# A decoder layer on eight cores: products whose activation's lo part comes last behind its own wait, and half of the query rotation on GpSimd

## The chip, the cores and the metric

The kernel runs on the eight cores of one Trainium2 chip. Each core takes one of the eight sequences of the batch (128 rows of 512 values), all weights, and computes its own result; the cores don't talk to each other. The time is the device time of the slowest core in microseconds. Five engines are programmed: TensorE (PE, with PEld for its weight loads), VectorE (DVE), ScalarE (ACT), GpSimd (POOL) and SyncE (SP), which issues every DMA.

## The reference

One layer, all of it in fp32: a norm and self attention with 32 query heads, 8 key heads and rotary positions; a norm and cross attention of 32 heads of 128 over 256 keys (128 of the context, 128 of the sequence itself); a norm and a feed-forward block with a router; then a last norm with gamma and beta.

```
q = q * cos + rotate_half(q) * sin;  k = k * cos + rotate_half(k) * sin
x = x + softmax(q k' / 4 + causal) v @ Wo            # self attention, 16 wide heads
x = x + softmax(q k' / sqrt(128)) v @ Wo             # cross attention, 32 heads of 128
h = relu(norm(x) @ up_w) ** 2
y = h @ down_w + (sum of the 2 largest logits) * (norm(x) @ fc1_w @ expert_w) @ fc2_w
out = norm(y) * gamma + beta + x
```

## The kernel before

Every engine's program is written out by hand, and every dependence is a semaphore: `a_...` is counted up by ScalarE, `v_...` by VectorE, `g_...` by GpSimd, `pe_...` by TensorE, `ld_...` by a DMA. An engine works strictly in the order of its own list, so an instruction that waits holds back all behind it.

**Hi and lo.** Most products are made from three passes. An fp32 operand is split into a hi part of type fp32r and the rest, the lo part. The hi part of an activation is written by ScalarE from the PSUM bank that holds the turned activation (L778), and the lo part after it by VectorE as bank minus hi (L978). The hi part of a weight tile (128x512) is written by ScalarE, the lo part by GpSimd (L344) or VectorE (L978). `split3` then issues hi x hi (L272), activation hi x weight lo (L273) and activation lo x weight hi (L274), for one chunk of 128 rows after another. `weight_product` waits for each weight tile's lo part (`lo_done`); for the activation its callers wait ahead of the first pass for the VectorE count (`v_xT`, `v_O`, `v_PT`, `v_hT`, `v_moeT`), that is for the lo part.

**Tables.** Which engine splits which weight tile, and where in its list, stands in the tables `EARLY_*`, `ACT_STEP`, `DVE_STEP`, `POOL_STEP` and `*_LATE`: (chunk, tile) pairs, where chunk q3 is the query weights of step 3, o1 the output weights of step 1, dn1 the second half of the down weights. A table's row for step u has its parts at fixed places of the step (behind the probabilities, behind the queries).

**Self attention's front.** VectorE does the norm's statistics, TensorE turns the centred rows (L381), then multiplies with the key weights (L433) and the query weights (L442; two halves of 16 heads, `self_queries`, in fp32). Ahead of all that, `warm_up` issues products of zeros that nobody reads (L407). VectorE rotates the keys, then both halves of the queries (L1029 to L1054), and splits them into `q_stack`; TensorE turns the stacks, ScalarE and VectorE copy them to `QTs`, and the scores of the 8 key heads follow (`self_scores`, L484 and L492). Head group j then goes through `self_max` (VectorE), `self_probs` (four exponentials on ScalarE, L846), `self_sum` (VectorE), `self_turn`, a hi copy, a lo subtraction and `self_values`.

**Cross attention** has 8 steps u of 4 heads each. Per step TensorE's list is: scores of two pairs p, queries of the next step, outputs of earlier steps, the turned probabilities of the two pairs (`turn_probs`, L632), queries turned, queries again, values (`values`). Between scores and turned probabilities lie VectorE's maxima (L1152), ScalarE's exponentials (L911) and VectorE's normalisation (L1168, L1170). The last step has `last_values` and `last_output` in halves.

**Feed-forward.** `fc` and `up` products on the turned, centred rows (`xTh`, `xTl`), then `turn_hidden`, `down` (two halves n, two sides) and `f2`. At the end of GpSimd's list `xb` (x plus beta) is made (L373).

## Time and profile before

| | us |
|---|---|
| median of 3 runs (163.99 to 164.23) | 164.08 |
| profiled execution, its own time | 162.55 |
| its span on the slowest core (core 2) | 159.6 |
| spans of the eight cores | 158.1 to 159.6 |

The profiled execution's own time is 2.95 us above its span and 1.53 us below the median. All statements on stretches refer to core 2 unless a core is named. A row of the timeline gives start, length, engine, line, operation, what is written and read, the shape, how many instructions are merged in it, and in brackets the engine's idle time ahead of it with what ended it. Matmul lengths overlap each other, so the pace of TensorE is the distance of starts.

### The profile page before, as it was taken

What the parts mean: (1) busy time and instruction counts of PE and PEld (TensorE: products, weight loads), DVE (VectorE), ACT (ScalarE), POOL (GpSimd) and SP (SyncE); (2) the same over time, 40 slices, a digit from 0 to 9 for tenths busy, and PEclk for the clock granted to TensorE, in tenths of its full rate; (3) what the DMA queues carried; (4) which work ended last, traced back from release to release, by engine and by line L of the source; (5) the groups of instructions that cost most, each with busy time, mean ns of one, the idle gap of its engine ahead of it and who ended that gap; (6) DMA issues with size and microseconds to landing.
All of it is one profiled execution on the core that took longest, in us unless ns stands there. A gap on an engine that the chain in (4) does not pass through costs nothing.

```text
span 159.6 us, 2408 instructions; the slowest of 8 cores (158.1 to 159.6 us)
## 1 busy us (share of the span) xinstructions
PE 146.2 (92%) x800; PEld 120.7 (76%) x800; DVE 113.7 (71%) x212; ACT 112.9 (71%) x269; POOL 93.1 (58%) x87
## 2 busy tenths in 40 slices
PE   7889969999999988898999999999999999899770
PEld 5568868867788867786888888888888587779670
DVE  3435999972531497948988778787788986877724
ACT  4115998879874477699999899898999851776100
POOL 7413499908599992932466562656626773986301
PEclk9999999999999999999999999999999999999997
DMA  5899999981004269995077392864809980000001
GB/s 134 220 372 331 343 339 212 196 304 64 0 4 162 101 224 255 302 312 226 2 220 306 111 318 103 281 244 126 332 8 320 302 301 1 4 0 0 0 0 66
DMA packets 5051, 28.50 MB, mean 179 GB/s; under 512 B 560, under 2 KB 816, under 8 KB 2096
## 3 DMA queue, kind: packets, MB, share of 16 engines
q1 hardware_dynamic: 5040, 28.36, 55.2%
q8 instruction: 6, 0.10, 0.3%
q14 instruction: 5, 0.04, 0.1%
HBM read 28.10 MB, written 0.26 MB: 178 GB/s over the span
## 4 chain that ended last, share of the span: by engine, by line
PE 66%; DVE 18%; ACT 7%; DMA 5%; issue 2%; SPq 0%; DVEq 0%
PE bank L272 17%; PE bank L274 16%; PE bank L273 16%; PE bank L381 6%; DMA raw<-w_sq_dram 5%; DVE lo_w L978 4%; PE bank L442 4%; PE bank L632 4%; DVE x_p L1170 2%; DVE x_nb L1152 2%; PE bank L556 2%; ACT hi_w L778 2%; DVE PTl L978 1%; ACT x_p L911 1%; ACT PTh L778 1%
## 5 line engine op out<-in xcount | busy, mean ns | idle before, releaser
L344 POOL TENSOR_TENSOR lo_w<-raw,hi_w 128x512 fp32r<-128x512 f32 (+1 forms) x60 | 79.5, 1351 | 44.7 <-ACT hi_w L778 22.2
L778 ACT ACTIVATE hi_w<-raw 128x512 fp32r<-128x512 f32 (+1 forms) x86 | 48.2, 635 | 0.0
L978 DVE TENSOR_TENSOR lo_w<-raw,hi_w 128x512 fp32r<-128x512 f32 x32 | 26.2, 854 | 0.3 <-ACT hi_w L778 0.2
L272 PE MATMUL bank<-hi_w,xTh 128*128 128x512 f32 (+1 forms) x52 | 21.0, 403 | 0.7 <-DVE xTl L978 0.7
L274 PE MATMUL bank<-hi_w,xTl 128*128 128x512 f32 (+1 forms) x52 | 20.1, 386 | 0.0
L273 PE MATMUL bank<-lo_w,xTh 128*128 128x512 f32 (+1 forms) x52 | 20.0, 384 | 0.0
L911 ACT ACTIVATE x_p<-bank,x_nb 128x256 f32<-128x256 f32 x32 | 14.8, 473 | 4.5 <-DVE x_nb L1152 4.5
L978 DVE TENSOR_TENSOR PTl<-bank,PTh 128x512 fp32r<-128x512 f32 x16 | 10.8, 688 | 6.4 <-ACT PTh L778 6.4
L1152 DVE TENSOR_REDUCE x_nb<-bank 128x2 f32<-128x512 f32 x16 | 11.0, 690 | 5.6 <-PE bank L274 5.5
L272 PE MATMUL bank<-hi_w,OTh 128*128 128x512 f32 (+1 forms) x36 | 14.3, 398 | 0.6 <-DVE OTl L978 0.5
L1170 DVE TENSOR_TENSOR x_p<-x_p,x_rec 128x512 f32<-128x512 f32 x16 | 13.0, 810 | 0.6
L273 PE MATMUL bank<-lo_w,OTh 128*128 128x512 f32 (+1 forms) x36 | 13.3, 370 | 0.0
L274 PE MATMUL bank<-hi_w,OTl 128*128 128x512 f32 (+1 forms) x36 | 13.3, 369 | 0.0
L778 ACT ACTIVATE PTh<-bank 128x512 fp32r<-128x512 f32 x16 | 9.3, 606 | 3.2 <-PE bank L632 3.2
L272 PEld LDWEIGHTS bank<-hi_w,xTh 128*128 128x128 f32 x52 | 9.8, 188 | 2.2 <-DVE xTl L978 0.9
L274 PEld LDWEIGHTS bank<-hi_w,xTl 128*128 128x128 f32 x52 | 9.8, 188 | 2.0
L632 PE MATMUL bank<-ident,x_p 128*128 128x128 f32 x64 | 9.6, 275 | 1.4 <-DVE x_p L1170 1.4
L273 PEld LDWEIGHTS bank<-lo_w,xTh 128*128 128x128 f32 x52 | 9.8, 189 | 1.3
L632 PEld LDWEIGHTS bank<-ident,x_p 128*128 128x128 f32 x64 | 7.5, 141 | 4.1 <-DVE x_p L1170 2.9
L846 ACT ACTIVATE s_p<-bank,s_nb 128x128 f32<-128x128 f32 x32 | 9.5, 373 | 1.2 <-DVE s_sum L1076 1.0
L321 POOL TENSOR_TENSOR rstd<-var_eps,half 128x1 f32<-128x1 f32 x4 | 2.2, 559 | 13.1 <-DVE var_eps L1002 13.1
L273 PE MATMUL bank<-KTl,QTh 128*128 128x256 f32 x32 | 9.0, 282 | 0.0
(165 smaller groups left out, 340.4 us busy)
## 6 DMA issues: line engine op xcount, KB each, us to landing
raw<-w_q_dram SPq DMA_DIRECT2D x8, 1024.0 KB, 11.8
raw<-w_o_dram SPq DMA_DIRECT2D x8, 1024.0 KB, 9.0
raw<-w_up_dram SPq DMA_DIRECT2D x2, 1024.0 KB, 8.0
raw<-w_dn_dram SPq DMA_DIRECT2D x2, 1024.0 KB, 7.6
raw<-w_sq_dram SPq DMA_DIRECT2D x2, 512.0 KB, 8.1
raw<-w_xk_dram SPq DMA_DIRECT2D x1, 1024.0 KB, 10.9
raw<-w_xv_dram SPq DMA_DIRECT2D x1, 1024.0 KB, 13.0
raw<-w_so_dram SPq DMA_DIRECT2D x1, 1024.0 KB, 15.2
```

Of the source, the lines that this page charges most:

```text
L272: pe.matmul(dst, lh, rh, start=start, stop=False)
L273: pe.matmul(dst, lh, rl, start=False, stop=False)
L274: return pe.matmul(dst, ll, rh, start=False, stop=stop)
L344: gp.tensor_tensor(lo_w[s][:, tile(c, t)], raw[s][:, tile(c, t)], f32(hi_w[s][:, tile(c, t)]), ALU.subtract).then_inc(g_wlo, 1)
L381: op = pe.transpose(dst[:, n * P:(n + 1) * P], src[:, n * P:(n + 1) * P], ident[:])
L632: op = pe.transpose(bank[4 + p][:, (2 * c + h) * P:(2 * c + h + 1) * P], x_p[:, k % 4, h, c * P:(c + 1) * P], ident[:])
L778: return act.activation(dst, src, ACT.Copy, scale=scale)
L846: op = act.activation(s_p[:, j % 2, c, :], bank[SCORES[j % 3]][:, c * P:(c + 1) * P], ACT.Exp, bias=s_nb[:, h:h + 1], scale=1.0, accum_out ...
L911: op = act.activation(x_p[:, k % 4, h, :], bank[2 + p][:, h * KEYS:(h + 1) * KEYS], ACT.Exp, bias=x_nb[:, k % 4, h:h + 1], scale=1.0, accu ...
L978: return dve.tensor_tensor(dst, src, f32(hi_part), ALU.subtract)
L1152: dve.tensor_reduce(x_nb[:, k % 4, :], bank[2 + p][:].rearrange("p (h k) -> p h k", h=2), AX.X, ALU.max, negate=True).then_inc(v_max, 1)
L1170: dve.tensor_tensor(x_p[:, k % 4, :, :], x_p[:, k % 4, :, :], x_rec[:, k % 4, :].unsqueeze(2).to_broadcast([P, 2, KEYS]), ALU.mult).then_i ...
```

## The change

1. **Passes reordered.** `weight_product` gets an argument `ll_done`. For all chunks it first issues hi x hi and hi x weight lo; then it waits for `ll_done`, and only then issues the passes with the activation's lo part. The callers now wait ahead of the first pass for the ScalarE count (`a_xT`, `a_O`, `a_hT`, `a_moeT`), and the VectorE count is `ll_done`. `values`, `last_values`, `self_values` and the first scores of a step get the same by hand. The number of matmuls in these products is unchanged.
2. **Self attention's front.** `warm_up` has 10 products in place of 8, and 4 more are put between the key product and the query product. Both key stacks are turned ahead of the second query half. ScalarE copies the second half of the queries out of PSUM, GpSimd rotates it and makes its lo part, ScalarE its two hi copies. Its turned stacks move into the loop over j (at j = 1 and j = 2), and the scores of group 2 to its front. ScalarE sums the first of each group's four exponentials by `accum_out`, VectorE the other three. `cTh`/`cTl` and the hi tiles of xk move back.
3. **Tiles moved.** The lo tiles q3 1,3 leave VectorE's step 0; it does q3 2,3 behind the probabilities of step 1. ScalarE's hi tiles o1 2,3 move from ahead of step 1's hi probabilities to behind its queries. GpSimd waits for `v_norm` 2 ahead of the lo tiles o0 2,3. In the feed-forward block VectorE's lo tile dn1 3 goes to GpSimd, and f2 1 behind both lo parts of the activations; GpSimd's `xb` waits for `v_moeT`.
4. In the last step `output(6, ...)` is cut as (0,1,2) and (3) around the first `turn_probs`, in place of (0,1), (2), (3). `latents_keys` writes bank 3 in place of 6.

```
-EARLY_POOL = [tiles("xk") + tiles("xv") + tiles("q0"), tiles("q1") + tiles("q2") + tiles("o0")]
+EARLY_POOL = [tiles("xk", 2, 3) + tiles("xk", 0, 1) + tiles("xv") + tiles("q0"), tiles("q1") + tiles("q2") + tiles("o0", 0, 1),
+              tiles("o0", 2, 3)]
...
+ACT_STEP += [[tiles("o1", 0), tiles("o1", 1), tiles("o1", 2, 3) + tiles("q4")]]
...
-DVE_STEP = [[[], tiles("q3", 1, 3)], [[], tiles("o1", 2, 3)]]
+DVE_STEP = [[[], []], [tiles("q3", 2, 3), tiles("o1", 2, 3)]]
...
-POOL_STEP = [[[], tiles("q3", 0, 2)], [[], tiles("o1", 0, 1)]]
+POOL_STEP = [[[], tiles("q3", 0, 1)], [[], tiles("o1", 0, 1)]]
...
+            gp.wait_ge(a_q1, 1)
+            for n in range(2):
...
+                gp.tensor_tensor(b3[:, :, n * HD:(n + 1) * HD], q3[:, :, (1 - n) * HD:(2 - n) * HD], sin3,
+                                 ALU.mult).then_inc(g_rope, 1)
+            gp.wait_ge(g_rope, 2)
+            gp.tensor_tensor(q3, q3, rope_n[:, 2 * SD:3 * SD].unsqueeze(1).to_broadcast([P, SH // 2, SD]),
+                             ALU.mult).then_inc(g_rope, 1)
+            gp.wait_ge(g_rope, 3)
+            gp.tensor_tensor(r3, q3, b3, ALU.add).then_inc(g_qrot, 1)
...
             weights_lo(EARLY_POOL[1])
+            gp.wait_ge(v_norm, 2)
+            weights_lo(EARLY_POOL[2])
...
-                    op = split3(pe, dst, l, r, hi_w[s][:, cols], lo_w[s][:, cols], start and n == 0,
-                                stop and n == len(firsts) - 1)
+                    pe.matmul(dst, l, hi_w[s][:, cols], start=start and n == 0, stop=False)
+                    pe.matmul(dst, l, lo_w[s][:, cols], start=False, stop=False)
+                if ll_done:
+                    pe.wait_ge(*ll_done)
+                for n, (l, first) in enumerate(zip(ll, firsts)):
+                    op = pe.matmul(dst, l, hi_w[s][:, first:first + width], start=False, stop=stop and n == len(firsts) - 1)
...
             def values(u):
-                pe.wait_ge(v_PT, 2 * u + 2)
+                pe.wait_ge(a_PT, 2 * u + 2)
...
             self_probs(0)
-            queries_turned(1)
+            act.wait_ge(g_qrot, 1)
+            copy(stack4[:, SH // 2:, 0:3:2, :],
+                 q_rot3[:, SH // 2:, :].unsqueeze(2).to_broadcast([P, SH // 2, 2, SD])).then_inc(a_qst, 1)
...
-            weights_split(DVE_LATE[3])
             hidden_lo(1)
             dve.wait_ge(a_moeT, 1)
             lo(moeTl[:], bank[4][:, LAT:2 * LAT].rearrange("p (k n) -> p k n", n=P), moeTh[:]).then_inc(v_moeT, 1)
+            weights_split(DVE_LATE[3])
```

TensorE's order in self attention's front, from the first warm-up to the first scores; `raw1` holds the query weights, `s_PTl` the zeros. Before:

```order
L407 MATMUL bank7<-s_PTl_118 128x512 x8
L381 MATMUL bank0<-ident_86,xn_71 128x128 x2
L381 MATMUL bank4<-ident_86,xn_71 128x128 x2
L433 MATMUL bank2<-raw0_50,xT_f_72 128x128 x4
L442 MATMUL bank1<-raw1_53,xT_f_72 128x256 x4
L442 MATMUL bank5<-raw1_53,xT_f_72 128x256 x2
L381 MATMUL bank2<-ident_86,k_stack_113 128x128 x4
L442 MATMUL bank5<-raw1_53,xT_f_72 128x256 x2
L381 MATMUL bank0<-ident_86,q_stack_112 128x128 x4
L381 MATMUL bank6<-ident_86,q_stack_112 128x128 x4
L381 MATMUL bank1<-ident_86,k_stack_113 128x128 x4
L484 MATMUL bank3<-mask_r_89,ident_r_87 128x512
```

And now:

```order
L431 MATMUL bank7<-s_PTl_118 128x512 x10
L401 MATMUL bank0<-ident_86,xn_71 128x128 x2
L401 MATMUL bank4<-ident_86,xn_71 128x128 x2
L457 MATMUL bank2<-raw0_50,xT_f_72 128x128 x4
L431 MATMUL bank7<-s_PTl_118 128x512 x4
L466 MATMUL bank3<-raw1_53,xT_f_72 128x256 x4
L401 MATMUL bank2<-ident_86,k_stack_113 128x128 x4
L401 MATMUL bank1<-ident_86,k_stack_113 128x128 x4
L466 MATMUL bank5<-raw1_53,xT_f_72 128x256 x4
L401 MATMUL bank0<-ident_86,q_stack_112 128x128 x4
L401 MATMUL bank6<-ident_86,q_stack_112 128x128 x4
L498 MATMUL bank3<-mask_r_89,ident_r_87 128x512
```

The four warm-up products stand ahead of the first query half, the second key stack has moved ahead of the second query half, and only the first two query stacks are left ahead of the scores.

VectorE's list in the feed-forward block, from the scaled expert output `moe` to the first statistics of the last norm; `lo_w4` is dn1, `lo_w5` is f2. Before:

```order
L1253 TENSOR_SCALAR moe_135<-bank5,route_105 128x256
L978 TENSOR_TENSOR lo_w4_61<-raw4_62,hi_w4_63 128x512
L978 TENSOR_TENSOR lo_w5_64<-raw5_65,hi_w5_66 128x512
L978 TENSOR_TENSOR hTl_142<-bank6,hTh_141 128x512
L978 TENSOR_TENSOR moeTl_138<-bank4,moeTh_137 128x256
```

And now:

```order
L1279 TENSOR_SCALAR moe_135<-bank5,route_105 128x256
L1011 TENSOR_TENSOR hTl_142<-bank6,hTh_141 128x512
L1011 TENSOR_TENSOR moeTl_138<-bank4,moeTh_137 128x256
L1011 TENSOR_TENSOR lo_w5_64<-raw5_65,hi_w5_66 128x512
```

The tile of dn1 is gone from this list, and that of f2 stands behind the two lo parts.

## Rows read from the trace of the kernel before

**Rows 1.** The page, busy time (share of the span) and count of each engine.

```profile
PE 146.2 (92%) x800; PEld 120.7 (76%) x800; DVE 113.7 (71%) x212; ACT 112.9 (71%) x269; POOL 93.1 (58%) x87
```

**Rows 2.** Stretch: us, busy PE, PEld, DVE, ACT, POOL; granted clock, DMA share, GB/s.

```profile
58.00:75.00 17.00, 14.96 (x82) 11.75 (x81) 13.78 (x20) 13.39 (x32) 7.78 (x7) 1.00 0.94 293
75.00:123.00 48.00, 48.00 (x273) 40.88 (x272) 39.82 (x71) 44.75 (x107) 26.09 (x21) 1.00 0.56 192
```

**Rows 3.** Timeline of TensorE on core 2, from the first warm-up to the first scores.

```profile
1.04 3.78 PE L407 MATMUL bank<-s_PTl 128*128 128x512 f32 x8 [1.04 <-DVE s_PTl L1012]
...
6.67 2.05 PE L433 MATMUL bank<-raw,xT_f 128*128 128x128 f32 x8
9.31 5.13 PE L442 MATMUL bank<-raw,xT_f 128*128 128x256 f32 x12 [0.59 <-DMA raw<-w_sq_dram]
...
17.12 0.40 PE L492 MATMUL bank<-Kbd,QTs 128*128 128x256 f32 x2
```

**Rows 4.** Timeline of core 0, the query product and what ran beside it.

```profile
9.52 2.86 PE L442 MATMUL bank<-raw,xT_f 128*128 128x256 f32 x12 [1.60 <-DMA raw<-w_sq_dram]
...
12.78 1.27 POOL L349 TENSOR_TENSOR cTl<-cT,cTh 128x512 fp32r<-128x512 f32 x1 [3.74 <-ACT cTh L778]
12.87 1.32 DVE L1057 CAST q_stack<-q_rot 128x256 fp32r<-128x256 f32 x1
```

**Rows 5.** Timeline of core 5, the same query product.

```profile
8.55 3.50 PE L442 MATMUL bank<-raw,xT_f 128*128 128x256 f32 x12
```

**Rows 6.** Timeline of core 2: first query half, first exponentials, a copy of VectorE beside GpSimd.

```profile
13.13 0.42 DVE L1029 TENSOR_TENSOR rope_a<-bank,rope_n 128x256 f32<-128x256 f32 x1 [2.51 <-PE bank L442]
...
14.77 0.42 DVE L978 TENSOR_TENSOR q_stack<-q_rot,q_stack 128x256 fp32r<-128x256 f32 x1
...
18.11 2.51 POOL L344 TENSOR_TENSOR lo_w<-raw,hi_w 128x512 fp32r<-128x512 f32 x2 [4.02 <-ACT hi_w L778]
...
18.48 1.14 ACT L846 ACTIVATE s_p<-bank,s_nb 128x128 f32<-128x128 f32 x4
...
20.16 0.67 DVE L1085 CAST Kbd<-bank 64x512 fp32r<-64x512 f32 x1
```

**Rows 7.** Timeline of core 2, steps 0 and 1 of cross attention.

```profile
44.30 15.48 POOL L344 TENSOR_TENSOR lo_w<-raw,hi_w 128x512 fp32r<-128x512 f32 x12
...
58.71 0.66 PE L632 MATMUL bank<-ident,x_p 128*128 128x128 f32 x4
...
58.77 1.57 DVE L1170 TENSOR_TENSOR x_p<-x_p,x_rec 128x512 f32<-128x512 f32 x1
...
60.39 0.65 PE L632 MATMUL bank<-ident,x_p 128*128 128x128 f32 x4 [1.02 <-DVE x_p L1170]
...
63.24 3.08 DVE L978 TENSOR_TENSOR lo_w<-raw,hi_w 128x512 fp32r<-128x512 f32 x2 [0.23 <-ACT hi_w L778]
...
67.57 0.50 PE L272 MATMUL bank<-hi_w,OTh 128*128 128x512 f32 x1 [0.49 <-DVE OTl L978]
...
68.22 0.69 DVE L1170 TENSOR_TENSOR x_p<-x_p,x_rec 128x512 f32<-128x512 f32 x1
...
73.17 0.50 PE L272 MATMUL bank<-PTh,Vh 128*128 128x512 f32 x1 [0.53 <-DVE PTl L978]
```

**Rows 8.** Timeline of core 2, last step of cross attention to `fc`.

```profile
127.33 0.66 PE L632 MATMUL bank<-ident,x_p 128*128 128x128 f32 x4 [0.35 <-DVE x_p L1170]
...
133.38 1.55 PE L407 MATMUL bank<-mask_r 128*128 128x512 f32 x6
...
136.61 0.39 PE L272 MATMUL bank<-hi_w,xTh 128*128 128x264 f32 x1 [0.67 <-DVE xTl L978]
```

**Rows 9.** Timeline of core 2, ahead of the last `down` products.

```profile
146.52 3.04 DVE L978 TENSOR_TENSOR lo_w<-raw,hi_w 128x512 fp32r<-128x512 f32 x2
...
147.45 0.60 ACT L778 ACTIVATE hTh<-bank 128x512 fp32r<-128x512 f32 x1 [0.98 <-PE bank L381]
...
150.22 0.39 PE L272 MATMUL bank<-hi_w,hTh 128*128 128x256 f32 x1 [1.17 <-DVE hTl L978]
```

More of the change, by code:

```diff
@@ L268, in lo_done @@
             return {"pool": g_wlo, "dve": v_wlo}[engine], count
-        def split3(pe, dst, lh, ll, rh, rl, start, stop):
-            pe.matmul(dst, lh, rh, start=start, stop=False)
-            pe.matmul(dst, lh, rl, start=False, stop=False)
-            return pe.matmul(dst, ll, rh, start=False, stop=stop)
         block = stack.enter_context(nc.Block())
@@ L382, in turn, with weight_product @@
                 op.then_inc(done, 1)
-            def weight_product(dst, lh, ll, c, firsts, start, stop, width=D):
+            def weight_product(dst, lh, ll, c, firsts, start, stop, width=D, ll_done=None):
                 s = slot(c)
-                for n, (l, r, first) in enumerate(zip(lh, ll, firsts)):
+                for n, (l, first) in enumerate(zip(lh, firsts)):
                     unit = WIDTH.get(c, D)
@@ L422, in _ @@
             pe.wait_ge(v_const, 1)
-            warm_up(8, bank[7], zeros_r)
+            warm_up(10, bank[7], zeros_r)
             pe.wait_ge(g_const, 4)
@@ L582, in latents_keys @@
             def latents_keys(kcs):
-                op = weight_product(bank[6][:], [xTh[:, kc, :] for kc in kcs], [xTl[:, kc, :] for kc in kcs], "xk",
-                                    [kc * D for kc in kcs], kcs[0] == 0, kcs[-1] == KC - 1)
+                pe.wait_ge(a_xT, 3 + kcs[0] // 2)
+                op = weight_product(bank[3][:], [xTh[:, kc, :] for kc in kcs], [xTl[:, kc, :] for kc in kcs], "xk",
+                                    [kc * D for kc in kcs], kcs[0] == 0, kcs[-1] == KC - 1, ll_done=(v_xT, 1 + kcs[0] // 2))
                 if kcs[-1] == KC - 1:
@@ L619, in scores @@
                 for h in range(2):
-                    op = split3(pe, bank[2 + p][:, h * KEYS:(h + 1) * KEYS], QTh[:, 2 * p + h, :], QTl[:, 2 * p + h, :],
-                                KTh[:, g, :], KTl[:, g, :], True, True)
+                    dst = bank[2 + p][:, h * KEYS:(h + 1) * KEYS]
+                    pe.matmul(dst, QTh[:, 2 * p + h, :], KTh[:, g, :], start=True, stop=False)
+                    pe.matmul(dst, QTh[:, 2 * p + h, :], KTl[:, g, :], start=False, stop=False)
+                    if p == 0 and h == 0:
+                        pe.wait_ge(v_qT, u + 1)
+                    op = pe.matmul(dst, QTl[:, 2 * p + h, :], KTh[:, g, :], start=False, stop=True)
                 op.then_inc(pe_xs, 1)
@@ L828, in keys_turned @@
                      bank[(2, 1)[n]][rows, :].rearrange("p (k n) -> p k n", n=P)).then_inc(a_Kbd, 1)
-            queries_hi_again(0)
             keys_turned(0, 0)
             keys_turned(0, 1)
-            queries_turned(0)
-            queries_hi_again(1)
-            weights_hi(EARLY_ACT[0])
+            stack4 = q_stack[:].rearrange("p h (s d) -> p h s d", d=SD).bitcast(F32R)
+            q_rot3 = q_rot[:].rearrange("p (h d) -> p h d", d=SD)
+            act.wait_ge(v_qrot, 1)
+            copy(stack4[:, 0:SH // 2, 2, :], q_rot3[:, 0:SH // 2, :]).then_inc(a_qst, 1)
+            keys_turned(1, 1)
+            act.wait_ge(pe_sq, 2)
+            copy(rope_a[:, KEYS:], bank[5][:, 0:KEYS]).then_inc(a_q1, 1)
+            act.wait_ge(pe_qst, 1)
+            copy(QTs[:, 0:KC, :], four(bank[0])).then_inc(a_QTs, 1)
+            act.wait_ge(ld_ctx, 16)
+            copy(cTh[:], cT[:]).then_inc(a_ctx, 1)
             def self_probs(j):
@@ L866, in _ @@
                 copy(s_PTh[:, j % 2, :], bank[6 - j % 2][:]).then_inc(a_sPT, 1)
-                if j == 0:
-                    keys_turned(1, 1)
+                if j == 1:
+                    act.wait_ge(pe_qst, 3)
+                    copy(QTs[:, 2 * KC:3 * KC, :], four(bank[1])).then_inc(a_QTs, 1)
+                weights_hi(EARLY_ACT[0][j - 2:j - 1] if j in (2, 3) else [])
             act.wait_ge(pe_srec, 1)
@@ L898, in _ @@
             act.wait_ge(g_rstd, 2)
-            copy(kn[:], bank[6][:], rstd[:]).then_inc(a_kn, 1)
+            copy(kn[:], bank[3][:], rstd[:]).then_inc(a_kn, 1)
             queries(0)
@@ L1106, in _ @@
                     scaled_lo(vv[0], bank[2][:, 0:P].rearrange("p (j d) -> p j d", d=SD), vv[1]).then_inc(v_vs, 1)
+                if j == 2:
+                    dve.wait_ge(pe_qst, 4)
+                    dve.tensor_copy(QTs[:, 3 * KC:, :], four(bank[1])).then_inc(v_QTs, 1)
             dve.wait_ge(a_srec, 1)
```

217 lines of the change are left out of this document (109 added, 108 removed).

## The prediction

> **What bounds the kernel now.** I read the page's busy times first, then stretches, then TensorE's own timeline. TensorE is busy 92% of the span [rows 1]. The stretches tell more than the mean: from 75 to 123 us it is busy all the time, while from 58 to 75 us it has 14.96 of 17 us [rows 2]. So nothing can be won in the steady steps of cross attention, except by fewer matmuls, and there are no fewer. What can be won is idle TensorE time ahead of a late operand. There are seven such places: self attention's front, the second turned probabilities of step 0, two in step 1, the last step, `fc`, and the last `down`. The prediction is a sum over these places. Whatever moves TensorE earlier at one of them moves all that follows, since the steady steps are as long as TensorE's own work and the DMA engines are busy there for a share of 0.56 only [rows 2].
>
> A 512-column pass is issued every 0.23 us, a 256-column pass every 0.12 us and a transpose every 0.11 us in the steady steps (seen in the timeline; 273 matmuls in 48 us [rows 2] fits the mixture). I price passes so.
>
> **Front (terms 1 and its bounds).** The query product's 12 records (two a matmul) take 5.13 us on core 2 [rows 3], 2.86 us on core 0 [rows 4], 3.50 us on core 5 [rows 5]. That is 0.43 us a record against 0.216: TensorE runs at 1.2 GHz on core 2 and at 2.4 GHz on core 0, and the granted clock of both is still shown as 1.00 or near, so here the pace has to be read. On core 2 the engine idled for 0.59 us and more ahead of 9.31, having ended the key product of 6.67 [rows 3]; on core 5 it went on without a break at 8.55 and reached the high pace in the middle of the product [rows 5]. The Trainium skill says the same ("TensorE: Matmul & The Clock Gate", Part 1): the default is the throttled state, and activity releases it; these rows agree.
>
> The four new warm-up products fill the pause. At 0.43 us each they run on core 2 from about 8.5 to 10.2, so the query product starts 0.9 us later than now. I take it that the clock then rises about there, as on core 5, since the engine is now unbroken from 6.67 on. The first half (8 records) then takes 1.9 us and ends at 12.1, against 12.9 now. VectorE needs 2.06 us from its first multiplication to the end of the lo part (13.13 to 15.19 [rows 6]), so that ends at 14.4. TensorE turns both key stacks (0.87), does the second half (8 records, 1.73) and is at 14.75; it no longer waits for the halves' interleaving. Turned stacks and one copy of 0.60 (a 512-wide copy [rows 9]) lead to first scores at 16.1, against 17.12 [rows 3]: 1.0 us earlier. Bounds: if every core has the high pace from the start, as core 0 had, the first scores come at 15.3, a gain of 1.8; if the pace rises no earlier than now, the added 1.7 us are paid and the first scores come at 17.4, a loss of 0.3. I take 1.0, since the rows of core 5 are the nearest case.
>
> **GpSimd's rotation.** Two multiplications of 128x128, one of 128x256 and one addition of 128x256. A 128x512 tile takes 1.29 us (15.48 for 12 [rows 7]). By elements the four cost 0.32+0.32+0.65+0.65 = 1.9 us; if every instruction cost as much as a whole tile, 5.2 us. I take 2.4 us, with a little for start and semaphores, as such short instructions have on every engine. It starts at about 15.4, when ScalarE has copied the second half, and ends at 17.8. ScalarE asks for it after the first exponentials, which come 1.0 us earlier than at 18.48 [rows 6] and take 1.1, so at 18.6: hidden with 0.8 us to spare. Behind that wait on ScalarE are the exponentials of group 1, and TensorE's turns wait for those. At 5.2 us it would be 2.0 us late, all of it on the path. In the loop over j TensorE has 8 more transposes (0.87) than now, but it idled for 0.98 us ahead of the first values, and ScalarE has one accumulation more per group, VectorE a quarter of a sum less. Worked through, TensorE passes the loop still about 1.0 us earlier.
>
> Against this part speaks a rule of the skill. First the rows: VectorE's cast of 256 values a row took 1.32 us on core 0 while GpSimd's `cTl` ran [rows 4], where a subtraction of that size takes 0.42 [rows 6], and a normalisation took 1.57 in place of 0.69 us at 58.77, inside GpSimd's row of 15.48 us [rows 7]. But VectorE's copy from PSUM at 20.16 took its 0.67 us while GpSimd was at work [rows 6]. The skill's "GPSIMD Engine Reference", section 1, says that GpSimd shares its SBUF interfaces with VectorE, with contention when VectorE has two SBUF inputs or a two-port mode. During the rotation VectorE reads only PSUM, so by rule and row it costs nothing; if any VectorE instruction waited, up to 2.4 us would be lost there.
>
> **Step 0 (term 2).** The second turned probabilities start 1.68 us after the first [rows 7], of which four transposes are 0.44. They wait for the normalisation of 1.57 us. With the two o0 tiles held back until `v_norm` 2, GpSimd does 10 tiles in place of 12, ends 2 x 1.29 us sooner at 57.2, and both normalisations run free at 0.69. Gain 1.15 us; 0 if GpSimd is late by more than a tile.
>
> **Step 1 (term 3).** VectorE's two q3 tiles take 3.08 us at 63.24 and hold up the maxima of this step; TensorE idles at 67.57 and at 73.17 [rows 7], 0.66 and 0.69 us by distance of starts. The tiles go, ScalarE has one o1 tile in place of three ahead of the hi probabilities, and `values` now starts on the hi part: 4 passes, 0.93 us, hide the 0.69 us subtraction. Both gaps and some startup vanish: 1.5 us. What is late next is ScalarE with six tiles in a row (each at most the 0.60 of a 512-wide copy [rows 9], some 3.4 us) ahead of `outputs_hi` of step 2; it costs about 0.1 and is in the sum. Bounds 0.7 (one gap stays) and 1.7.
>
> **Last step (term 4).** The second turned probabilities stay at 127.33, tied to the normalisation [rows 8], but the three passes that followed them (3 x 0.23 = 0.70 us) now stand ahead of them. Values and outputs start on hi parts. By VectorE's chain of five short subtractions I get the warm-up at 133.38 to come at 132.75: 0.6 us, bounds 0.2 and 0.8.
>
> **`fc` (term 5).** 0.67 us idle at 136.61 for `xTl` [rows 8]; ScalarE's `xTh` comes one VectorE instruction sooner. 0.45 us, bounds 0.3 and 0.5.
>
> **Last `down` (term 6).** TensorE idles 1.17 us (1.33 by starts) at 150.22 for `hTl`, because VectorE first spends 3.04 us on two tiles; the hi part had come at 147.45 + 0.60 [rows 9]. Now the tiles are gone from there and TensorE runs through: 1.35 us. f2 1 follows at about 149.7, needed at 150.5; if GpSimd's `xb` gets ahead of it, it comes at 150.9 and costs 0.35.
>
> **Edits at nothing:** `latents_keys` in bank 3, the `cTh` move and the xk tiles lie beside busy TensorE time; passes reordered in the steady steps wait for nothing there now. Two more warm-up products ahead of the turned rows cost 0.05.
>
> **Sum:** 1.0 + 1.15 + 1.5 + 0.6 + 0.45 + 1.35 = 6.05 us. The profiled execution goes from 162.55 to 156.5, its span from 159.6 to 153.5; from the median of 164.08, 1.53 above the profiled one, **158.0 us**.
>
> **Rivals.**
> A. The rotation on GpSimd is late, as 8-wide pieces go slower there than a straight tile. For: no row shows such a shape. Against: 0.8 us of slack. At the upper bound 2.0 us: 160.0.
> B. The clock rises no earlier; the warm-ups are paid, and term 1 is -0.3: 159.3.
> C. A wait takes the place of those removed in steps 0 and 1: ScalarE was busy 13.39 of 17 us there [rows 2] and is given first place in more waits. Half of terms 2 and 3 is lost: 159.3.
> D. Slower than before: ScalarE waits at the rotation, in the middle of its list, and all of self attention behind it. It decides from 3.2 + 6.05 = 9.2 us for the four instructions, seven times a tile; at 10 us the time is 164.9.
> E. It doesn't do what it says: the lo parts are late for reasons that remain (tiles' lo parts, not the activation's), and the gaps only move: 163.8 to 164.4.
>
> **Chances.** Forecast (156.8 to 158.8) 0.60; A 0.13; B 0.12; C 0.09; D 0.03; E 0.03. A measurement of this kernel tells some 0.2% (0.3 us) from no change. Faster 0.95, same 0.02, slower 0.03. The low end takes the upper bounds of terms 1 and 3 (7.1 us: 157.0) and a little for startup times: 156.7. The high end takes in A, B and C alone, and not A with B together (161.3): 160.3.
>
> **What would show it.** First scores at 16.1 on the slowest core; every core's query product at 0.216 us a record from about 10.3 on; the four rotating instructions in 2.4 us and no idle time of ScalarE for GpSimd; VectorE's normalisation at 58 us in 0.69; 7.6 to 8.0 us in place of 8.68 between the turned probabilities of steps 0 and 1; no TensorE idle over 0.3 us from 58 to 125 us; the last `down` right behind the one before. A first score after 17.1, or a new idle row "for ScalarE" in steps 1 and 2, would prove it wrong.

## The result and the profile after

The changed kernel takes **159.2 us** (median of 4, 158.97 to 159.29) beside 164.16 us for the kernel before in the same comparison (median of 4, 163.99 to 164.4): a ratio of 0.9695, 95% interval 0.9677 to 0.9713. Forecast were 158.0 (156.7 to 160.3). The profiled execution took 159.29 us with a span of 156.4; 156.5 and 153.5 were forecast for these. So against its own profiled execution the forecast was 2.8 us too low, and the 1.53 us that I added for the difference to the median hid half of that. That the time lies in the range is owed to these 1.53 us, and so in part to luck.

In several runs below, cores hold a lower clock for long stretches, whatever the kernel; kernels are therefore compared by the spans of cores whose mean granted clock was at least 0.985.

The page of the changed kernel, slowest core (core 6): span, busy time, and the clock and GpSimd rows of the 40 slices.

```profile
span 156.4 us, 2420 instructions; the slowest of 8 cores (154.8 to 156.4 us)
...
PE 147.5 (94%) x806; PEld 124.1 (79%) x806; DVE 107.6 (69%) x205; ACT 113.6 (73%) x277; POOL 96.2 (61%) x93
...
POOL 7331984999899929336263662556625864699411
PEclk9999999999899999889998898999989989999996
```

The clock row is new. Before, TensorE's granted clock stood at 1.00 from the warm-up to the last microseconds on all eight cores; now it dips. Stretches of core 6 show how far (columns as in [rows 2]):

```profile
41.00:44.40 3.40, 3.27 (x15) 2.78 (x16) 1.43 (x6) 1.59 (x5) 2.75 (x4) 0.81 0.03 5
63.10:69.80 6.70, 6.70 (x33) 5.70 (x32) 6.34 (x11) 5.47 (x15) 2.53 (x2) 0.81 0.97 313
70.00:82.00 12.00, 12.00 (x71) 10.40 (x70) 10.42 (x19) 11.83 (x29) 5.99 (x5) 1.00 0.60 184
82.10:88.60 6.50, 6.50 (x33) 5.54 (x32) 5.00 (x10) 5.43 (x15) 3.87 (x4) 0.81 0.53 174
...
58.00:75.00 17.00, 17.00 (x93) 14.65 (x91) 13.37 (x22) 15.46 (x39) 10.07 (x8) 0.92 0.81 253
75.00:123.00 48.00, 48.00 (x260) 41.36 (x259) 38.49 (x69) 43.17 (x102) 25.07 (x20) 0.93 0.70 203
```

The last two answer to [rows 2]. From 58 to 75 TensorE has no pause left (17.00 of 17, against 14.96), as forecast. From 75 to 123 it is as busy as before but does 260 matmuls in place of 273: the time went into the clock. The dips of core 6 are six stretches, 31.6 us in all; on every core they make 30 to 32 us. They come in pairs of cores (0 and 1, 2 and 3, and so on dip within 0.5 us of each other), not on a die at once.

What a dip costs is read from whole steps: a steady step takes 9.70 us at 1.00. On core 2, which was at 0.81 from 92.0 to 107.2, it takes 11.06, the distance of the first turned probabilities of two steps:

```profile
95.61 0.70 PE L665 MATMUL bank<-ident,x_p 128*128 128x128 f32 x4
...
106.67 0.69 PE L665 MATMUL bank<-ident,x_p 128*128 128x128 f32 x4
```

So 12.3% of a dip is lost (1.36 of 11.06), less than the clock's 18.75%. At full clock 512-column passes were issued every 232 ns, more than the 213 that 512 columns take at 2.4 GHz; in the dip they were issued every 263 ns, which is just what they take at 0.8125 of it. 31.6 x 0.123 = **3.9 us** on core 6.

Core 6's TensorE in the front, and what else the prediction spoke of (timeline: start, us, engine, line, out<-in, count, idle before and its releaser):

```profile
7.06 1.22 PE L457 MATMUL bank<-raw,xT_f 128*128 128x128 f32 x8
8.03 1.17 PE L431 MATMUL bank<-s_PTl 128*128 128x512 f32 x4
9.60 1.99 PE L466 MATMUL bank<-raw,xT_f 128*128 128x256 f32 x8 [0.40 <-DMA raw<-w_sq_dram]
...
12.30 1.89 PE L466 MATMUL bank<-raw,xT_f 128*128 128x256 f32 x8
...
15.38 0.51 PE L508 MATMUL bank<-Kbd,QTs 128*128 128x256 f32 x2
...
16.68 0.72 POOL L359 TENSOR_TENSOR q_rot<-rope_a,rope_b 128x256 f32<-128x256 f32 x1
...
17.75 0.65 ACT L812 ACTIVATE q_stack<-q_rot 128x512 fp32r<-128x512 f32 x1
...
56.93 0.69 DVE L1196 TENSOR_TENSOR x_p<-x_p,x_rec 128x512 f32<-128x512 f32 x1
...
57.25 1.09 PE L665 MATMUL bank<-ident,x_p 128*128 128x128 f32 x8
...
134.90 0.39 PE L412 MATMUL bank<-hi_w,xTh 128*128 128x264 f32 x1 [0.22 <-ACT xTh L812]
...
146.38 0.69 DVE L1011 TENSOR_TENSOR hTl<-bank,hTh 128x512 fp32r<-128x512 f32 x1 [1.49 <-ACT hTh L812]
146.99 0.41 DVE L1011 TENSOR_TENSOR moeTl<-bank,moeTh 128x256 fp32r<-128x256 f32 x1
147.32 0.68 DVE L1011 TENSOR_TENSOR lo_w<-raw,hi_w 128x512 fp32r<-128x512 f32 x1
```

The key product at 7.06 takes 1.22 us against 2.05 [rows 3], the query product goes at 0.216 us a record, the normalisation takes 0.69 us and not 1.57 [rows 7], the eight transposes of step 0 stand in one row where there were two with 1.02 us between [rows 7], and nothing idles ahead of the last `down` [rows 9].

### The profile page after: what moved, and what is told of

Read it like the earlier page. It is cut to its first block, busy times and chain, and to the rows that moved or that the text cites. A ratio compares the mean times of both kernels' runs of the same rounds, so it can differ in the third digit from the quotient of the medians.

```text
span 156.4 us, 2420 instructions; the slowest of 8 cores (154.8 to 156.4 us)
## 1 busy us (share of the span) xinstructions
PE 147.5 (94%) x806; PEld 124.1 (79%) x806; DVE 107.6 (69%) x205; ACT 113.6 (73%) x277; POOL 96.2 (61%) x93
## 4 chain that ended last, share of the span: by engine, by line
PE 75%; ACT 9%; DVE 7%; DMA 5%; issue 1%; SPq 1%; DVEq 0%; ACTq 0%
PE bank L412 14%; PE bank L417 14%; PE bank L413 14%; PE bank L401 6%; PE bank L665 5%; DMA raw<-w_sq_dram 5%; ACT s_p L875 5%; PE bank L671 3%; PE bank L675 3%; PE bank L672 2%; PE bank L586 2%; PE bank L651 2%; PE bank L650 2%; PE bank L654 2%; PE bank L466 1%; ACT s_PTh L812 1%
## 5 line engine op out<-in xcount | busy, mean ns | idle before, releaser
L1011 DVE TENSOR_TENSOR lo_w<-raw,hi_w 128x512 fp32r<-128x512 f32 x31 | 23.3, 784 | 0.0
L417 PE MATMUL bank<-hi_w,xTl 128*128 128x512 f32 (+1 forms) x52 | 18.6, 392 | 0.0
L1196 DVE TENSOR_TENSOR x_p<-x_p,x_rec 128x512 f32<-128x512 f32 x16 | 12.1, 757 | 0.6
L417 PE MATMUL bank<-hi_w,OTl 128*128 128x512 f32 (+1 forms) x36 | 12.0, 387 | 0.0
L875 ACT ACTIVATE s_p<-bank,s_nb 128x128 f32<-128x128 f32 x32 | 10.2, 387 | 1.2 <-DVE s_nb L1100 0.8
L665 PEld LDWEIGHTS bank<-ident,x_p 128*128 128x128 f32 x64 | 8.4, 149 | 2.6 <-DVE x_p L1196 0.6
L665 PE MATMUL bank<-ident,x_p 128*128 128x128 f32 x64 | 10.3, 294 | 0.1
L650 PE MATMUL bank<-KTh,QTh 128*128 128x256 f32 x32 | 9.0, 281 | 0.0
```

Source lines behind the costliest of these rows:

```text
L417: op = pe.matmul(dst, l, hi_w[s][:, first:first + width], start=False, stop=stop and n == len(firsts) - 1)
L650: pe.matmul(dst, QTh[:, 2 * p + h, :], KTh[:, g, :], start=True, stop=False)
L665: op = pe.transpose(bank[4 + p][:, (2 * c + h) * P:(2 * c + h + 1) * P], x_p[:, k % 4, h, c * P:(c + 1) * P], ident[:])
L875: op = act.activation(s_p[:, j % 2, c, :], bank[SCORES[j % 3]][:, c * P:(c + 1) * P], ACT.Exp, bias=s_nb[:, h:h + 1], scale=1.0, accum_out ...
L1011: return dve.tensor_tensor(dst, src, f32(hi_part), ALU.subtract)
L1196: dve.tensor_tensor(x_p[:, k % 4, :, :], x_p[:, k % 4, :, :], x_rec[:, k % 4, :].unsqueeze(2).to_broadcast([P, 2, KEYS]), ALU.mult).then_i ...
```

## The theory, its rival, and the account by places

**Theory:** the pauses went as forecast, 6 to 7 us; the lower granted clock took 3.9 back. **Rival:** part of the pauses came back as others (ScalarE's waits, GpSimd's rotation, passes that are longer in the new order). What tells them apart is a core that ran the changed kernel at 1.00 throughout. Run e5, below, has four. The table takes TensorE's starts of the same instructions; "clean" is core 3 of e5, the slowest of the four.

| Place | before, core 2 | after, core 6 | after, clean | gain, clean | forecast |
|---|---|---|---|---|---|
| start to first scores | 17.12 | 15.38 | 15.88 | 1.24 | 1.0 |
| to self attention's output | 20.50 | 20.36 | 20.34 | 0.16 | 0 |
| to first turned probabilities | 21.09 | 21.51 | 21.10 | 0 | 0 |
| to the second | 1.68 | 0.43 | 0.44 | 1.24 | 1.15 |
| to step 1's, then step 2's | 8.68 + 9.82 | 8.34 + 9.54 | 7.98 + 9.08 | 1.44 | 1.5 |
| four steps | 38.88 | 40.68 | 38.83 | 0.05 | 0 |
| last step, to the last warm-up | 16.77 | 17.05 | 16.21 | 0.56 | 0.6 |
| to the latent product of `fc` | 10.00 | 9.54 | 9.53 | 0.47 | 0.45 |
| to the last `down` and f2, and the end | 15.03 | 13.61 | 13.62 | 1.41 | 1.35 |
| span | 159.6 | 156.4 | 153.0 | 6.6 | 6.05 |

(Rounding apart, each column adds up to its span.) The columns "after, core 6" and "after, clean" differ in the rows where core 6 dips: 0.41, 0.36, 0.46, 1.85 and 0.84 us, 3.9 in all, the price worked out above, found in another way.

## Experiments

e1 to e4 ran on one chip, e5 to e8 and later e12 on another, e9 to e11 on a third. Which chip gave the first result is not on record. "Clean cores" below gives the median span of the cores so chosen, with their number in brackets.

**e1, the order alone.** The kernel before, its products in the new order:

```diff
-    op = split3(pe, dst, l, r, hi_w[s][:, cols], lo_w[s][:, cols], ...)
+    pe.matmul(dst, l, hi_w[s][:, cols], ...)
+    pe.matmul(dst, l, lo_w[s][:, cols], ...)
+for n, (l, first) in enumerate(zip(ll, firsts)):
+    op = pe.matmul(dst, l, hi_w[s][:, first:first + width], ...)
```

> The kernel before with one edit: in the weight products and the value products the passes with the activation's lo part come last, as in the changed kernel, but every wait stays ahead of the first pass. No pause is closed. After the change the granted clock was 0.8125 for about 31 us of each core's span, where it was 1.00 before; this asks whether the order of the passes alone brings that. Theory 'pauses' (the clock falls because TensorE no longer pauses): clock 1.00 from 20 us on, time 164.1 (163.7 to 164.5). Rival 'order' (the new order of passes brings it): 0.8125 for tens of us on most cores, mean clock 0.94 to 0.97, and 164.1 plus about 31 x 0.12 = 3.7 us, so 167.8.

Measured: 170.5 us, the kernel before on the same chip 170.7. Neither expectation had that: on this chip the kernel before itself holds a lower clock on pairs of cores. Spans and clocks of e1 by core:

```profile
core 0: 167.3 us, clock 0.883
...
core 3: 158.9 us, clock 0.997
core 4: 159.9 us, clock 0.992
```

On core 0 the clock is 0.81 from 64 us to the end, 103 us; cores 2 to 5 have 1.00. Clean cores: 159.35 (16) against 158.6 (20) of the kernel before, whose own clean cores differ by 2 us and more, and its steps on a clean core take what they took before, to 0.1 us. So the order by itself gains nothing. Nor does it bring more of the low clock here: with it 24 of 40 spans were under 0.985, without it 36 of 56. A chip can have the low clock with the old order as well.

**e2, the changed kernel in the old order.** Each activation's lo pass stands again chunk by chunk; its own wait now comes after two passes (in `values` after one).

```diff
+    pe.matmul(dst, l, hi_w[s][:, cols], ...)
+    pe.matmul(dst, l, lo_w[s][:, cols], ...)
+    if ll_done and n == 0:
+        pe.wait_ge(*ll_done)
+    op = pe.matmul(dst, r, hi_w[s][:, cols], ...)
-for n, (l, first) in enumerate(zip(ll, firsts)): ...
```

> The changed kernel with the passes of weight and value products in the order of before (hi, lo, activation's lo for each chunk), the lo part's own wait now ahead of the first such pass, one or two passes in. Pauses of up to about 0.3 us come back ahead of each first lo pass. Theory 'pauses': the clock still falls to 0.8125 about as often, time 159.2 to 160.0. Rival 'order': clock 1.00 after 20 us, and the time falls by 3.7 us less what the small pauses cost (1 us at most): 155.5 to 156.5.

Measured: 155.74 us (155.4 to 157.4), all cores clean at 153.4 (32 spans). By the words of the expectation this would be the rival "order"; e1 and e5 show that it is the chip. What it does show is what the lo passes' place is worth: from step 1's turned probabilities to step 2's it is 9.58 us against 9.08, the last step 16.45 against 16.21, `fc` 9.75 against 9.53, the last `down` 8.37 against 8.26: 1.1 us in sum, as 153.4 is against e5's 152.3.

**e3, lo parts of the weights zero.**

```diff
-gp.tensor_tensor(lo_w[...], raw[...], f32(hi_w[...]), ALU.subtract)
+gp.tensor_tensor(lo_w[...], f32(hi_w[...]), f32(hi_w[...]), ALU.subtract)
```

> The changed kernel with the same instructions, but GpSimd and VectorE subtract hi from hi in place of hi from raw, so that the weights' lo parts are all zero: the computation leaves the lo parts of the weights out. A quarter of TensorE's columns then stream zeros. If the clock falls by how much current TensorE's data draw, it stays at 1.00 (or falls for under 10 us), and the time is 159.2 - 3.7 = 155.5 (155.0 to 156.3). If it falls by how busy TensorE is, whatever the data, the time stays 159.2 and the clock at 0.94 to 0.98.

Measured: 155.75 us, all cores clean at 152.2. The kernel leaves the lo parts of the weights out. The time is as expected, but e2 and e4 kept the clock on this chip with full data, so it decides nothing.

**e4, without the six warm-up products.**

```diff
-warm_up(10, bank[7], zeros_r)
+warm_up(8, bank[7], zeros_r)
-warm_up(4, bank[7], zeros_r)
```

> The changed kernel without its six added warm-up products (8 at the start in place of 10, none ahead of the query product). My forecast had them bring the high pace to the query product of every core. If so, the query product's records go at about 0.43 us again on the cores that paused, and the first scores come about 1 us later on the slowest core: 160.0 to 160.4. Rival (the clock rises no earlier for them): the time falls by 0.2 to 1.0 us, 158.2 to 159.0. The falls to 0.8125 later on stay in both; if they go, early activity counts for them.

Measured: 156.5 us, which reads as 0.8 us slower than e2 and e3 beside it. First scores come between 13.65 and 17.38 us, where the changed kernel has 13.9 to 15.4 (15.9 in e5). Core 5's TensorE, then core 1's in the same execution and core 4's in the kernel before:

```profile
6.31 1.13 PE L457 MATMUL bank<-raw,xT_f 128*128 128x128 f32 x8
9.43 3.68 PE L466 MATMUL bank<-raw,xT_f 128*128 128x256 f32 x8 [2.00 <-DMA raw<-w_sq_dram]
...
9.40 1.99 PE L466 MATMUL bank<-raw,xT_f 128*128 128x256 f32 x8 [2.00 <-DMA raw<-w_sq_dram]
...
9.21 2.86 PE L442 MATMUL bank<-raw,xT_f 128*128 128x256 f32 x12 [2.02 <-DMA raw<-w_sq_dram]
```

and two stretches of core 5:

```profile
6.30:9.00 2.70, 1.13 (x8) 0.95 (x8) 0.93 (x5) 0.83 (x3) 2.01 (x2) 1.00 0.91 269
9.50:12.90 3.40, 3.40 (x8) 2.65 (x9) 0.00 (x0) 0.00 (x0) 0.00 (x0) 0.50 1.04 417
```

Core 5 had 2.4 GHz, waited 2.00 us for the transfer, and was granted 0.50, 1.2 GHz, for the first half of the query product. Core 1 beside it and core 4 of the kernel before waited as long without the four products and kept 2.4 GHz. Over all traces without them, 10 cores had a fast key product and then a wait of 1.2 us or more, and two of them fell (core 5 here, core 1 of e8); with them no core fell, but the longest wait that they left was 1.76 us. So that the four products hold the clock over the wait is not shown; it would fit, and a shorter wait would fit as well. What the two at the start do is shown: with eight, four of the eight cores did the key product at 0.213 us a record (core 3 2.05 us in all), and 18 of 32 over the four kernels with eight; with ten none of 80 did, in the changed kernel as in e10. The forecast had the rise some 3 us later than it is, and had priced the two at 0.05 us of cost.

**e5, the changed kernel again.**

> The changed kernel again, unchanged, beside the next three. Three near copies of it just ran on another chip at a granted clock of 1.00 from 20 us to the end (155.7 to 156.5 us), while the kernel before ran there with pairs of cores at 0.8125 from 64 us on. Theory 'chip and moment' (which pairs of cores fall to 0.8125 differs from chip to chip): a chip that leaves the other kernels at 1.00 leaves this one too, and it takes 155.9 (155.4 to 156.4). Rival 'kernel' (it is this order of passes with these data): 0.8125 for some 30 us on every core, as before, and 159.2.

Measured: 162.85 us (162.0 to 164.2), the kernel before 167.4 (165.8 to 168.6). Both expectations fell: half the chip is clean and half is not, in all nine executions.

```profile
core 3: 153.0 us, clock 0.993
core 4: 160.2 us, clock 0.912
```

The stretch from 75 to 123 us of the two, core 3 and then core 4, shows that nothing but the clock differs:

```profile
75.00:123.00 48.00, 48.00 (x271) 40.97 (x270) 41.34 (x71) 44.85 (x108) 27.27 (x21) 1.00 0.64 217
...
75.00:123.00 48.00, 48.00 (x246) 41.39 (x245) 37.01 (x67) 41.86 (x100) 22.79 (x18) 0.87 0.61 192
```

Clean cores: 152.3 (36 spans, at most 153.1); of the kernel before on this chip 158.8 (25, at most 159.8). **6.5 us is what the change saves on cores that keep the clock**; 6.05 was forecast. Core 4 has 69 us at 0.81, and 69 x 0.123 = 8.5 added to 152.3 is 160.8, near its 160.2. It also rules the rival out: the clean cores reach the forecast place by place, and have no new pause.

**e6, the waits for the lo parts first, order and tables as changed** (in cross attention and behind it).

```diff
+if ll_done:
+    pe.wait_ge(*ll_done)
 for n, (l, first) in enumerate(zip(lh, firsts)):
     ...
-if ll_done:
-    pe.wait_ge(*ll_done)
 for n, (l, first) in enumerate(zip(ll, firsts)):
```

> The changed kernel with the new order of passes, but the wait for the activation's lo part stands ahead of the first pass again, in the weight products, value products and scores of cross attention and the last part (self attention's are left as they are). It asks what the own wait is worth. By my terms: step 1 some 0.7, step 0 and the other steps nothing, last step 0.4, fc 0.45, last down little, since VectorE's tiles are gone from there (0.2): 1.7 us over the changed kernel on the same chip, bounds 1.0 and 3.0. Rival: the tables do it all, and the wait is worth under 0.5 us.

Clean cores: 154.45 (24 spans), 2.15 us over e5; expected were 1.7, within 1.0 to 3.0. TensorE on core 3, where the pauses are again:

```profile
69.70 0.47 PE L670 MATMUL bank<-PTh,Vh 128*128 128x512 f32 x1 [0.64 <-DVE PTl L1009]
...
125.20 0.36 PE L670 MATMUL bank<-PTh,Vh 128*128 128x256 f32 x1 [0.44 <-DVE PTl L1009]
...
133.32 0.36 PE L414 MATMUL bank<-hi_w,xTh 128*128 128x264 f32 x1 [0.72 <-ACT xTh L810]
```

Step 1 loses 0.9, the last step 0.7, `fc` 0.5, the last `down` 0.05: the sizes of my terms for the hi parts' head start.

**e7, the tables of before, order and waits as changed.**

```diff
-EARLY_POOL = [..., tiles("q1") + tiles("q2") + tiles("o0", 0, 1), tiles("o0", 2, 3)]
+EARLY_POOL = [..., tiles("q1") + tiles("q2") + tiles("o0")]
-DVE_STEP = [[[], []], [tiles("q3", 2, 3), tiles("o1", 2, 3)]]
+DVE_STEP = [[[], tiles("q3", 1, 3)], [[], tiles("o1", 2, 3)]]
-            weights_split(DVE_LATE[3])       (behind moeTl)
+            weights_split(DVE_LATE[3])       (ahead of hidden_lo(1))
```

> The changed kernel with the tables of tiles of before (o0 all ahead on GpSimd, q3 1 and 3 on VectorE in step 0, three o1 tiles on ScalarE ahead of the hi probabilities, dn1 3 on VectorE ahead of the last hidden lo part); order of passes and own waits as changed. It asks what the moved tiles are worth: the second turned probabilities come at least 1.15 us late again, step 1 loses 0.8, the last down 1.1 of its 1.35 (four passes of 0.12 us cover the rest): 3.0 us over the changed kernel on the same chip, bounds 2.2 and 3.8. Rival: the own waits do it, and the tables are worth under 1.5 us.

Clean cores: 154.35 (24 spans), 2.05 us over e5; 3.0 were expected (2.2 to 3.8), so it lies below my bounds. Step 0 loses 1.23 and step 1 0.7, as expected; the last `down`, for which I expected 1.1, loses nothing. VectorE on core 0:

```profile
56.89 1.57 DVE L1192 TENSOR_TENSOR x_p<-x_p,x_rec 128x512 f32<-128x512 f32 x1
...
142.83 1.94 DVE L1007 TENSOR_TENSOR lo_w<-raw,hi_w 128x512 fp32r<-128x512 f32 x2
144.69 0.68 DVE L1007 TENSOR_TENSOR hTl<-bank,hTh 128x512 fp32r<-128x512 f32 x1
```

The same two tiles that took 3.04 us [rows 9] take 1.94. In the kernel before GpSimd added `xb` beside them; here, as in the changed kernel, `xb` waits for `v_moeT`. `xb` in the kernel before, then the two tiles and `xb` in e12, where the lo part is waited for first, as before:

```profile
147.27 1.75 POOL L373 TENSOR_TENSOR xb<-x_in,bet 128x512 f32<-128x512 f32 x1
...
144.60 1.95 DVE L1005 TENSOR_TENSOR lo_w<-raw,hi_w 128x512 fp32r<-128x512 f32 x2
...
147.65 1.29 POOL L389 TENSOR_TENSOR xb<-x_in,bet 128x512 f32<-128x512 f32 x1 [2.25 <-DVE moeTl L1005]
```

So 1.1 us of VectorE's 3.04 go with `xb` beside it, which one added wait removes, and the eight hi and lo passes ahead of the first lo pass (8 x 0.12 us) cover the rest. No run takes that wait out by itself. The Trainium skill, "GPSIMD Engine Reference", section 1, names a VectorE instruction with two SBUF inputs as one that contends with GpSimd; the subtraction of the tiles is one, and the traces agree (3.04 against 1.94 us, and 1.57 against 0.69 for a normalisation).

**e8, the kernel before with zero lo parts.** The edit of e3 made in the kernel before.

> The kernel before with GpSimd and VectorE subtracting hi from hi, so that the weights' lo parts are zero (left out of the result), nothing else changed. If the clock falls by what the data draw, then on a chip where pairs of cores of the kernel before fall to 0.8125 (spans of 167 to 171 us), these stay at 1.00 with spans of 157.5 to 160.5 us, and the time is about 162.5 to 164. If it is the busy share alone, this falls as often as the kernel before. On a chip where before stays at 1.00 it tells nothing, and takes 164.1.

Measured: 159.7 us (159.4 to 160.6), and the low clock is nearly gone: 0 to 13 us of 0.81 on a core, where the kernel before had mean clocks of 0.91 to 0.95 on cores 4 to 7.

```profile
core 4: 156.9 us, clock 0.995
...
core 6: 157.5 us, clock 0.977
```

It fits a low clock that depends on the data, but the run changes more than the data: clean cores stand at 156.8, 2.0 us below the kernel before. With one tensor read twice GpSimd's twelve tiles take 12.03 us in place of 15.48 [rows 7] and end ahead of the normalisation of step 0, which takes 0.69 us, and the pause there goes as well. Data and pause are not separated.

**e9, GpSimd's rotation 1.8 us longer.**

```diff
-for n in range(2):
+for k, n in enumerate((0, 1, 0, 1, 0, 1)):
+    if k in (2, 4):
+        gp.wait_ge(g_rope, k)
```

> The changed kernel with GpSimd's two multiplications of 128x128 done three times over: four instructions of 0.44 us more, so that the rotated second half comes 1.76 us (and a little for the starts) later. It asks how much slack the rotation has. I had forecast 0.8 us; the trace after shows it ending some 0.4 us before ScalarE takes it up. Theory 'hidden, with 0.4 us of slack, and on the path beyond it': the scores' loop gets longer by 1.4 us less the pauses there, so first scores to self attention's output takes 21.0 to 21.8 us in place of 20.37, and all after it as much later: 0.7 to 1.4 us. Rival 'covered further by TensorE's pauses': under 0.3 us.

Measured: 157.6 us; first scores to self attention's output takes 22.0 to 22.9 us in place of 20.37, above the 21.0 to 21.8 of the expectation. The multiplications took 1.89 us more (2.77 against 0.88), and 1.7 to 2.5 were lost, in spite of the slack. ScalarE and TensorE of core 6, and a stretch behind it:

```profile
18.06 0.63 ACT L814 ACTIVATE q_stack<-q_rot 128x512 fp32r<-128x512 f32 x1 [1.45 <-POOL q_rot L361]
...
19.87 0.66 PE L403 MATMUL bank<-ident,s_p 128*128 128x128 f32 x4 [2.08 <-ACT s_p L877]
```

```profile
21.40:24.90 3.50, 3.30 (x12) 2.97 (x13) 2.95 (x6) 2.83 (x10) 2.29 (x3) 0.51 1.01 372
```

The slack was about 0.35 us (rotation's end 17.40, taken up at 17.75 in the trace after), not my 0.8. Beyond it a pause of 2.08 us opens in TensorE, and on this core 1.5 us after its end the granted clock falls to 0.50 for 3.4 us. All eight cores show such a pause and such a stretch, which begins between 0.6 us before and 1.6 us after the pause's end. So here the pause is paid twice.

**e10, the warm-up products alone, in the kernel before.**

```diff
-warm_up(8, bank[7], zeros_r)
+warm_up(10, bank[7], zeros_r)
+warm_up(4, bank[7], zeros_r)
 pe.wait_ge(ld_sq, 16)
```

> The kernel before with the warm-up products alone: ten at the start in place of eight, four ahead of the query product; nothing else changed. If they bring the high pace to every core's query product by themselves, its records go at 0.216 us on all eight cores, and the first scores of the slowest core come 0.8 to 1.5 us sooner than its 17.2 (15.7 to 16.4): 163.0 where the clock stays at 1.00 after 20 us, spans of 158.3 at most. Rival (they are paid and bring nothing, or the front is bound by its copies): first scores at 17.0 or later, spans up to 159.5 and more. Stages behind the front as before.

First scores between 14.85 and 16.70, every record of the query product at 0.216 us on all cores; the slowest core gains 0.5 us on 17.24, less than the 0.8 to 1.5 expected. Its query product waited for the transfer:

```profile
9.98 2.86 PE L442 MATMUL bank<-raw,xT_f 128*128 128x256 f32 x12 [1.42 <-DMA raw<-w_sq_dram]
...
15.14 1.06 PE L381 MATMUL bank<-ident,q_stack 128*128 128x128 f32 x8 [0.99 <-issue]
```

The kernel took 171.2 us, the kernel before 170.8 there, both with pairs of cores at 0.81. Clean cores: 158.7 (7) against 159.05 (18, at most 160.8).

**e11, two steps moved in self attention's loop.** An attempt at a faster kernel: the values' lo part ahead of the first probabilities' on VectorE, and a copy of ScalarE moved ahead.

```diff
+if j == 1:
+    act.wait_ge(pe_qst, 3)
+    copy(QTs[:, 2 * KC:3 * KC, :], four(bank[1])).then_inc(a_QTs, 1)
 act.wait_ge(pe_sPT, j + 1)
 ...
-if j == 1: ...
```

> The changed kernel with two steps of self attention's loop moved: VectorE makes the values' lo part ahead of the first probabilities' lo part, in its idle time, and ScalarE copies the third turned query stack ahead of the second probabilities' hi part. TensorE paused 0.65 us for the first and 0.30 for the second. If both go, first scores to self attention's output takes 19.5 to 19.9 us in place of 20.37, and the kernel gets 0.5 to 0.9 us faster. Rival (the next groups' exponentials are late instead, ScalarE being busy all through the loop): 20.2 to 20.5, no gain.

20.25 us in place of 20.37, so the rival. TensorE's 0.40 us for `Vbl` (the second pass of the first values) is gone; what it waits for in the loop is ScalarE, whose exponentials are no earlier (core 3):

```profile
19.46 0.66 PE L401 MATMUL bank<-ident,s_p 128*128 128x128 f32 x4 [0.52 <-ACT s_p L875]
21.82 0.51 PE L508 MATMUL bank<-Kbd,QTs 128*128 128x256 f32 x2 [0.16 <-ACT QTs L812]
```

The kernel took 155.9 us, clean cores 152.3 (32), the same as e5. No version tried is measurably faster than the changed kernel.

**e12, the front and the bare order.** The edits of e6 and e7 together.

> The changed kernel with both the tables of before and the waits for the lo parts ahead of the first pass in cross attention and the last part: what is left of the change is self attention's front (with its warm-up products and GpSimd's rotation) and the bare order of the passes. Without the moved tiles the last down product took 8.27 us, with the waits ahead 8.31, against 9.80 before and 8.26 after: either alone was enough there. If so, taking both back brings the 9.80 back (+1.5 us), the last step and fc as with the waits ahead (+1.2), step 0 and step 1 as with the old tables or worse (+1.9 to 2.7). On cores at a granted clock of 1.00 the spans' median goes from 152.3 to 157.2 (156.5 to 158.0), against 158.8 of the kernel before: the front alone is worth 1.6. Rival (the parts add up singly: 2.1 + 2.1): 156.4 and the last down under 8.6.

Clean cores: 156.25 (6 spans), against 157.2 expected and 156.4 of the rival: the parts add up singly. The last `down` takes 8.62 us, not 9.80; what is left of the change there is that `xb` still waits for `v_moeT`. Against the kernel before (158.3 beside e12, 12 spans; 158.8 beside e5) the front and that wait are worth 2.0 to 2.5 us. A core at the low clock and one without it:

```profile
core 3: 165.4 us, clock 0.884
core 4: 156.6 us, clock 0.991
```

Here the low clock came at 63 us and stayed for 102 us, as in e1 and e10, and not in the stretches of 4 to 25 us of e5 to e7 on the same chip. But the kernel before changed in the same way between the two: beside e5 its cores 4 to 7 had mean clocks of 0.91 to 0.95, beside e12 four to eight of its cores 0.81 to 0.89. So this difference can't be put down to the kernel.

## Why the prediction was right, and where it was not

- **Direction and sum of the pauses:** right. 6.05 forecast, 6.5 measured on clean cores (e5). The steps from the second turned probabilities of step 0 to the first of step 1 take 7.98 us there, at the upper end of the 7.6 to 8.0 named as a sign, and 8.34 on core 6 with its dip.
- **Step 0 and step 1 (terms 2 and 3):** 1.24 for 1.15, 1.44 for 1.5. The tables carry the first, and tables and waits about half each of the second (0.7 and 0.9 us, e7 and e6).
- **Last step and `fc` (terms 4 and 5):** 0.56 for 0.6, 0.47 for 0.45; both rest on the own waits (e6).
- **Last `down` (term 6):** 1.41 for 1.35, but the tiles' removal, to which the prediction put all of it ("VectorE first spends 3.04 us on two tiles", "Now the tiles are gone from there"), is not needed for it. With the tiles left there the gain is the same (e7), with them gone and the lo part waited for first it is 0.05 smaller (e6), and with both taken back only 0.36 of it is lost (e12). The rest I put down to `xb`, which no longer runs beside VectorE's two tiles; the prediction had `xb` only as a risk for f2 1.
- **Front (term 1):** 1.24 to 1.74 for 1.0. "The clock then rises about there" was mis-sized: it rises before the key product, with the two more warm-up products at the start, which I had as a cost of 0.05 us (e4, e10). The pause of 0.59 us was also not what set core 2 apart from core 0, which paused for 1.60 [rows 4]: core 2's key product was slow already (2.05 us [rows 3], 1.13 on core 0).
- **Rotation:** 2.49 us for 2.4 (14.91 to 17.40), hidden, but with 0.35 us to spare and not 0.8; my price for rival A, 2.0 us for 2.8 us more of rotation, was too low by e9, where 1.89 us more cost 1.7 to 2.5.
- **Rivals B, C, E:** no trace of them. ScalarE's longest wait in steps 0 and 1 is 0.82 us, for the queries, and was 0.81 before.
- **What was missing:** a term for the granted clock. The step "the steady steps are as long as TensorE's own work" took 1.00 for given, since [rows 2] shows it. After the change it was 0.92 and 0.93 there, and 3.9 us went. The time still fell into the range since 1.53 us for the median stood on the other side, which was luck; in the first comparison the other executions of the kernel before may have had dips too, as the profiled one is 1.5 us shorter than they are, but their clock is not on record.

**What stays open** is why the clock dipped after the change in the first comparison, where it had not in the profiled execution before. Shown is that the loss is of that size (by steps, and by clean against other cores). The order of passes alone (e1) and the warm-up products alone (e10) were tried only on chips where the kernel before falls anyway, and changed little of it there. The changed kernel itself had dips both times that it was profiled; its near copies e2, e3, e4, e9 and e11 had none in their profiled executions on two other chips, where the kernel before lost some 9 us to it on pairs of cores. So with the change there can be more or less of the low clock, as chip and moment have it. One idea is that the pauses in steps 0 and 1, followed by full load, call for it: e1, e10 and e12 all have them and all fell at 63 to 66 us. Against it stands that the changed kernel, without these pauses, fell at 62 to 65 us on all eight cores of its first trace. It was not tried by itself.

## What to carry to other kernels

Read the granted clock by stretches on all cores before and after, and compare kernels on cores that kept it: here that split a gain of 3.1 us in span (by the table) into 7.0 won (the clean gains, with 1.74 for the front) and 3.9 lost. Split a wait for two operands where the second comes late, and let the passes that need only the first go ahead: four passes hid each 0.69 us subtraction. When VectorE is late, look first at what GpSimd does beside it; at the last `down`, with one GpSimd addition held back, moving the tiles added at most 0.36 us.
